# A twelve-stage attention kernel: weights, keys and mask loaded one stage earlier, and the mask's bias made by ScalarE

### What does this kernel compute?

```python
x = x + _L0_xattn_ref(_layernorm(x), ctx_1024, ...)
x = x + _L0_attn_ref(_layernorm(x), ...)
x = x + _L0_ffn_ref(_layernorm(x), ...)
x = x + _L1_xattn_ref(ctx_1024, _layernorm(x), mask_BxS2_bk1, ...)    # masked, projected attention
x = x + _L1_attn_ref(_layernorm(x), ...)
x = x + _L1_ffn_ref(_layernorm(x), ...)                               # 8 experts
x = x + _L2_xattn_ref(_layernorm(x), ctx_1024, ctx_1024, ...)         # linear attention, small here
x = x + _L2_attn_ref(_layernorm(x), ...)                              # small
x = x + _L2_ffn_ref(_layernorm(x), ...)                               # 8 experts
x = x + _L3_xattn_ref(_layernorm(x), ctx_1024, ctx_1024, mask_BxSxS2_ik1)   # last attention to the context
...
def _L1_ffn_ref(x, wr, br, W1, b1, W2, b2):
    keys = jnp.einsum('btd,d->bt', x, wr) + br
    expert_idx = jnp.mod(jnp.floor(keys).astype(jnp.int32), W1.shape[0])
    out = jnp.zeros_like(x)
    for e in range(W1.shape[0]):
        h = jax.nn.relu(jnp.einsum('btd,df->btf', x, W1[e]) + b1[e])
        y = jnp.einsum('btf,fd->btd', h, W2[e]) + b2[e]
        out = jnp.where((expert_idx == e)[..., None], y, out)
    return out

def _L3_xattn_ref(queries, keys, values, mask):
    ...
    sim = jnp.einsum('bhqd,bhkd->bhqk', q, k) / jnp.sqrt(jnp.float32(d_head))
    bias = NEG_BIAS * (1.0 - mask.astype(sim.dtype))[:, None]
    sim = sim + bias
    weights = jax.nn.softmax(sim, axis=-1)
    ...
```

### Which lines change?

The stages get on-chip tiles that outlive them, so that a stage's loads can be issued in the stage before it, with semaphores handed on from one to the next.

- The first context chunk, its statistics and the three projection weights of the masked projected attention are loaded at the end of the feed forward before it. GpSimd no longer normalizes half of the first chunk; VectorE does both halves.
- The first two experts of both dense feed forwards are loaded in the stage before. Inside the loop a slot's first matrix is reloaded once its first products are done, and the second matrix later, when the expert is done.
- The weights of the two small stages are loaded at the end of the earlier feed forward.
- The last attention's keys are two tiles, one for each group. The first is filled with ones in the earlier feed forward, after the gate is made, and loaded in the small linear attention; the second is filled with ones in the later feed forward, after its gate, and loaded at the start of the last attention. Several of the last attention's tiles lie where the experts' weights were.
- The mask of the last attention is loaded by SyncE, 4 pieces in the small linear attention and 10 in the small chunked attention, with 4 slots, and ScalarE makes the bias there.

```diff
+class FirstParts:
+    def __init__(self, s, A):
+        self.A = A
+        s.hand_on(A, "raw_in", "mean_in", "rstd_in", "wq_in", "wk_in", "wv_in")
+    def sp(self, sp):
+        A = self.A
+        raw, mean, rstd, weights = first_parts(A)
+        sp.dma_start(raw, A["ctxT"][:, :, 0:CH]).then_inc(A["sems"]["raw_in"], 16)
+        for name, dst in (("mean", mean), ("rstd", rstd)):
+            sp.dma_start(dst, A["ctx_" + name][0:CH].partition_broadcast(128)).then_inc(A["sems"][name + "_in"], 16)
+        for name, dst in zip(("wq", "wk", "wv"), weights):
+            sp.dma_start(dst, A["L1_xattn_" + name]).then_inc(A["sems"][name + "_in"], 16)
...
     def pool(self, pool):
         s = self.s
-        if self.norm_dram is not None:
-            self.norm_part(pool, 0, 0)
         self.pool_context(pool, 0)
...
# masked projected attention, SyncE and VectorE
-            pa.sp_raw(sp, 0)
-            pa.sp_norm(sp, 0)
-            pa.sp_weights(sp)
-            pa.sp_late_weights(sp)
             pa.sp(sp)
...
-            pa.norm_part(dve, 0, 1)
+            for c in range(DC):
+                pa.norm_part(dve, 0, c)
...
# small linear attention
-            sp.dma_start(wq[:, :, :], A["L2_xattn_wq"]).then_inc(s.sem("wq_in"), 16)
-            sp.dma_start(wd[:, :, :], A["L2_xattn_dense_w"]).then_inc(s.sem("wd_in"), 16)
-            load_rows(sp, s, A, [("g", g, "L2_xattn_ln_gamma"), ("b", b, "L2_xattn_ln_beta"), ("bd", bd, "L2_xattn_dense_b")])
+            keys.load_mask(sp, raw, keys.early)
             sp.wait_ge(s.sem("att"), DC)
...
             nx.act(act)
+            keys.act_keys(act, 0)
             nq.act(act)
+            keys.act_mask(act, raw, keys.early)
             ny.act(act)
...
# LastKeys
+        self.early = range(4)
+        self.late = range(4, NCH)
+    def act_keys(self, act, g):
+        A = self.A
+        for part, b in (("ctx_high", 0), ("ctx_low", 1), ("ctx_high", 2)):
+            act.dma_start(self.kst[g][b:128:4, :].bitcast(F32), A[part][32 * g:32 * g + 32, :]).then_inc(A["sems"][f"k_in{g}"], 16)
-    def pool_keys(self, pool):
-        for g in range(2):
-            pool.memset(self.kst[:, g, :].bitcast(F32), 1.0).then_inc(self.s.sem("k_ones"), 1)
+    def pool_keys(self, pool, g):
+        pool.wait_ge(self.s.sem("gate"), 1)
+        pool.memset(self.kst[g][:, :].bitcast(F32), 1.0).then_inc(self.s.sem("k_ones"), 1)
-    def pool_mask(self, pool, raw):
-        s = self.s
-        for n in range(NCH):
-            pool.wait_ge(s.sem(f"raw_in{n % 2}"), (n // 2 + 1) * 16)
-            pool.tensor_scalar(self.bias[:, n * CH:(n + 1) * CH], raw[:, n % 2, :], NEG, -NEG, ALU.mult, ALU.add).then_inc(s.sem("bias"), 1)
+    def load_mask(self, sp, raw, chunks):
+        s = self.s
+        for i, n in enumerate(chunks):
+            if i >= 4:
+                sp.wait_ge(s.sem("bias"), i - 3)
+            sp.dma_start(raw[:, i % 4, :], self.A["mask_ik1"][:, n * CH:(n + 1) * CH]).then_inc(s.sem(f"raw_in{i % 4}"), 16)
+    def act_mask(self, act, raw, chunks):
+        s = self.s
+        for i, n in enumerate(chunks):
+            act.wait_ge(s.sem(f"raw_in{i % 4}"), i // 4 * 16 + 16)
+            act.activation(self.A["key_bias"][:, n * CH:(n + 1) * CH], raw[:, i % 4, :], ACT.Copy, scale=NEG, bias=-NEG).then_inc(
+                s.sem("bias"), 1)
...
# last attention, SyncE and TensorE
             values(0)
             values(1)
+            for seg in range(NS):
+                keys(1, seg)
...
             def loaded(g, seg):
-                if g >= 2:
-                    pe.wait_ge(s.sem(f"k_in{g % 2}{seg}"), g // 2 * 48)
+                if g == 0:
+                    pe.wait_ge(s.sem("k_in0"), 48)
+                else:
+                    pe.wait_ge(s.sem(f"k_in{g % 2}{seg}"), (g // 2 + g % 2) * 48)
...
# small chunked attention
-            hd.sp(sp)
-            op.sp(sp)
+            first.sp(sp)
+            keys.load_mask(sp, raw, keys.late)
...
             act.activation(std[:, :], var[:, :], ACT.Sqrt).then_inc(s.sem("k_std"), 1)
+            keys.act_mask(act, raw, keys.late)
...
+class FirstExperts:
+    def sp(self, sp):
+        A = self.A
+        for j in range(2):
+            sp.dma_start(self.w1[:, j, :, :], A[self.prefix + "W1"][j:j + 1, :, :, :]).then_inc(A["sems"][f"w1_in{j}"], 16)
+            sp.dma_start(self.w2[:, j, :, :], A[self.prefix + "W2"][j:j + 1, :, :, :]).then_inc(A["sems"][f"w2_in{j}"], 16)
...
# DenseExperts.sp
-        for j in range(2):
-            self.load(sp, j, j)
-            if j == 0:
-                sp.dma_start(self.b1[:, :], A[p + "b1"]).then_inc(s.sem("b1_in"), 16)
-                sp.dma_start(self.b2[:, :], A[p + "b2"]).then_inc(s.sem("b2_in"), 16)
+        sp.dma_start(self.b1[:, :], A[p + "b1"]).then_inc(s.sem("b1_in"), 16)
+        sp.dma_start(self.b2[:, :], A[p + "b2"]).then_inc(s.sem("b2_in"), 16)
         with sp.Fori(0, self.E // 2 - 1) as it:
             for j in range(2):
+                e = it * 2 + (2 + j)
+                sp.wait_ge(s.sem("h_ps"), (it * 2 + (j + 1)) * (self.FC // 4))
+                sp.dma_start(self.w1[:, j, :, :], A[p + "W1"][bass.ds(e, 1), :, :, :]).then_inc(s.sem(f"w1_in{j}"), 16)
+            for j in range(2):
+                e = it * 2 + (2 + j)
                 sp.wait_ge(s.sem("expert_ps"), it * 2 + (j + 2))
-                self.load(sp, j, it * 2 + (2 + j))
+                sp.dma_start(self.w2[:, j, :, :], A[p + "W2"][bass.ds(e, 1), :, :, :]).then_inc(s.sem(f"w2_in{j}"), 16)
...
# earlier feed forward
             ex.sp(sp)
+            small.sp(sp)
...
             nx.act(act)
-            keys.act_keys(act)
...
-            keys.pool_keys(pool)
+            keys.pool_keys(pool, 0)
...
# later feed forward
-            for n in range(2):
-                keys.act_mask(act, raw, n)
             nx.act(act)
...
-            for n in range(2, NCH):
-                keys.act_mask(act, raw, n)
...
-            keys.pool_mask(pool, raw)
+            keys.pool_keys(pool, 1)
...
# feed forward before the masked projected attention, and the recurrent attention before the earlier dense feed forward
             load_rows(sp, s, A, [("nw", nw, "L0_ffn_norm_w")])
+            soon.sp(sp)
...
             sp.dma_start(wdn[:, :, :], A[PFX + "W_down"]).then_inc(s.sem("wdn_in"), 16)
+            first.sp(sp)
```

More of the change, by code:

```diff
@@ L29 @@
 NEG = 954.0 * 2 ** 20
-HELD = 3 * S2
+AHEAD = 8192
+SOON = 4 * CH + 3 * DC * 512
+SMALL = 2 * DC * D + 3 * D + 4 * DC * D
+KEYS = AHEAD + 2 * S2
+HELD = AHEAD + 3 * S2
 class Stage:
@@ L88, in sem, with hand_on, take_over @@
         return self.sems[name]
+    def hand_on(self, A, *names):
+        for name in names:
+            A["sems"][name] = self.nc.alloc_semaphore(f"{self.name}_ahead_{name}")
+    def take_over(self, A, *names):
+        for name in names:
+            self.sems[name] = A["sems"].pop(name)
     def block(self):
@@ L194, in pe_dense, with first_parts @@
     return mm
+def first_parts(A):
+    raw, mean, rstd = A["soon"][:, 0:2 * CH], A["soon"][:, 2 * CH:3 * CH], A["soon"][:, 3 * CH:4 * CH]
+    weights = A["soon"][:, 4 * CH:SOON].rearrange("p (w c e) -> p w c e", w=3, c=DC)
+    return raw.rearrange("p (c k) -> p c k", c=DC), mean, rstd, [weights[:, i, :, :] for i in range(3)]
+class FirstParts:
[10 more added lines that the diff above has]
+            sp.dma_start(dst, A["L1_xattn_" + name]).then_inc(A["sems"][name + "_in"], 16)
 class ProjectedAttention:
@@ L214, in __init__ @@
         E, P = self.E, self.P
-        self.raw = s.sb("raw", [128, DC, CH])
+        self.raw = s.sb("raw", [128, DC, CH]) if norm_dram is None else first_parts(A)[0]
         self.ctx = [s.sb(f"ctx_{i}", [128, 2, DC, CH], F32R) for i in ("high", "low")]
@@ L226, in __init__ @@
                   self.v[:, 1, :, :].rearrange("p t e -> p (t e)"))
-        self.wq_raw, self.wk_raw, self.wv_raw = (v[:, 0:DC * E].rearrange("p (c e) -> p c e", c=DC) for v in places)
+        if norm_dram is None:
+            self.wq_raw, self.wk_raw, self.wv_raw = (v[:, 0:DC * E].rearrange("p (c e) -> p c e", c=DC) for v in places)
+        else:
+            self.wq_raw, self.wk_raw, self.wv_raw = first_parts(A)[3]
         if side is not None:
@@ L230, in __init__ @@
         if norm_dram is not None:
-            self.mean, self.rstd = s.sb("mean", [128, CH]), s.sb("rstd", [128, CH])
+            _, self.mean, self.rstd, _ = first_parts(A)
             self.gain = s.sb("gain", [128, 2, DC])
@@ L1121, in stage_l1_xattn @@
     H = 8
-    with Stage(nc, "l1x", fast=2 * (2 * DC * CH + 2 * DC * H * 64 + H // 2 * T + 2 * CH + DC * T)) as s:
+    with Stage(nc, "l1x", fast=2 * (2 * DC * CH + 2 * DC * H * 64 + H // 2 * T + 2 * CH + DC * T), held=SOON) as s:
+        s.take_over(A, "raw_in", "mean_in", "rstd_in", "wq_in", "wk_in", "wv_in")
         lat, latT = s.sb("lat", [128, D]), s.sb("latT", [128, DC, T])
@@ L1189, in stage_l2_xattn @@
 def stage_l2_xattn(nc, A, x, ident):
```

(130 more changed lines are left out.)

4 lines of the change are left out of this document (removed).

### What does the profiler show before the change?

The page is one execution under the profiler, slowest core; times in us unless marked ns, Lnnn a source line. Parts: engine busy times, 40 slices in busy tenths (PEclk is TensorE's granted clock), DMA queues, the critical chain, the costliest instruction groups (busy, mean ns, idle before and its releaser), DMA issues. The chain is left out here.

```text
span 2948.8 us, 68628 instructions
## 1 busy us (share of the span) xinstructions
PE 2626.8 (89%) x25956; PEld 2228.8 (76%) x25956; DVE 1729.1 (59%) x4341; ACT 1364.3 (46%) x2569; POOL 695.1 (24%) x911
## 2 busy tenths in 40 slices
PE   7999999999999999977589999998555678999973
PEld 6888888888888888867468888887344557888862
DVE  4566656666566665666756555555643447666526
ACT  4555555555555555536445565654000014555541
POOL 1323123232132231220065544450020111010100
PEclk9999999999999999988789999999767689999985
DMA  4011111011110111007321111110363532444210
GB/s 156 17 49 39 51 52 45 20 52 39 51 51 14 52 39 39 14 23 274 106 91 64 64 64 64 59 42 2 124 248 142 197 128 90 135 130 130 71 35 20
DMA packets 64248, 227.22 MB, mean 77 GB/s; under 512 B 12012, under 2 KB 21952, under 8 KB 58368
## 3 DMA queue, kind: packets, MB, share of 16 engines
q1 hardware_dynamic: 59104, 198.39, 19.2%
q10 hardware_dynamic: 2528, 16.16, 1.4%
q0 software_dynamic: 2304, 8.39, 0.8%
HBM read 196.85 MB, written 26.05 MB: 76 GB/s over the span
## 5 line engine op out<-in xcount | busy, mean ns | idle before, releaser
L416 PE MATMUL l0x_psum<-l0x_fast 128*128 128x512 f32 x1764 | 433.6, 398 | 3.5 <-DVE l0x_fast L629 2.3
L416 PEld LDWEIGHTS l0x_psum<-l0x_fast 128*128 128x128 f32 x1764 | 324.4, 189 | 69.3 <-DVE l0x_fast L629 2.6
L551 ACT ACTIVATE l0x_sbuf<-l0x_sbuf 128x896 f32<-128x896 f32 x224 | 233.6, 1043 | 231.6 <-DVE l0x_sbuf L649 231.6
L1508 ACT ACTIVATE l3x_sbuf<-l3x_psum 128x512 f32<-128x512 f32 x392 | 221.1, 599 | 197.5 <-PE l3x_psum L1449 190.7
L1576 DVE CUSTOM_DVE_ANT_0 l3x_sbuf<-l3x_psum,key_bias,l3x_sbuf 128x896 f32<-128x896 f32 x224 | 249.5, 1150 | 91.5 <-PE l3x_psum L1431 76.7
L396 PE MATMUL l0x_psum<-l0x_fast 128*128 128x448 f32 x1344 | 293.9, 368 | 4.3 <-POOL l0x_fast L748 4.3
L396 PEld LDWEIGHTS l0x_psum<-l0x_fast 128*128 128x128 f32 x1344 | 253.4, 189 | 29.1 <-issue 4.4
L649 DVE CUSTOM_DVE_ANT_0 l0x_sbuf<-l0x_psum,l0x_sbuf 128x896 f32<-128x896 f32 x224 | 249.0, 1149 | 21.8 <-PE l0x_psum L431 21.7
L783 POOL TENSOR_TENSOR l0x_sbuf<-l0x_sbuf 128x2 f32<-128x2 f32 x112 | 32.2, 287 | 898.8 <-ACT l0x_sbuf L568 898.8
L635 DVE TENSOR_TENSOR l0x_fast<-l0x_psum,l0x_fast 128x448 fp32r<-128x448 f32 x224 | 136.8, 616 | 140.0 <-ACT l0x_fast L526 140.0
L1447 PE MATMUL l3x_psum<-l3x_fast,key_bias 128*128 128x256 f32 x784 | 208.2, 295 | 0.7 <-DVE l3x_fast L1586 0.7
(11 more groups left out here) (697 smaller groups left out, 5364.4 us busy)
## 6 DMA issues: line engine op xcount, KB each, us to landing
last_keys<-ctx_high SPq DMA_DIRECT2D x84, 224.0 KB, 3.0
l1f_sbuf<-in_L_ffn_W SPq DMA_DIRECT2D x16, 1024.0 KB, 7.8
l2f_sbuf<-in_L_ffn_W SPq DMA_DIRECT2D x16, 1024.0 KB, 8.6
l0x_sbuf<-in_ctxT SPq DMA_DIRECT2D x14, 896.0 KB, 6.2
l0x_sbuf<-in_ctx_rows SPq DMA_DIRECT2D x14, 896.0 KB, 4.3
ctx_high<-l0x_fast SPq DMA_DIRECT2D x14, 896.0 KB, 7.8
ctx_low<-l0x_fast SPq DMA_DIRECT2D x14, 896.0 KB, 10.3
l1x_sbuf<-in_ctxT SPq DMA_DIRECT2D x14, 896.0 KB, 4.9
```

Of the source, the lines that this page charges most:

```text
L416: mm = pe.matmul(ps[:, :], x[:, c, t * T:(t + 1) * T], weights[w][:, c, :], start=(j == 0), stop=(j == len(products) - 1))
L551: act.activation(self.p[:, (2 * m + a) % 4, 0:width], self.sm[:, a, 0:width], ACT.Exp, scale=-1.0, bias=self.negm[:, n % 2, 2 * pr + a:2 * ...
L1508: act.activation(p[:, u % R, :, :, :].rearrange("p h a t -> p (h a t)"), ps_t[slot["tiles", u]][:, :], ACT.Exp).then_inc(s.sem("p"), 1)
```

### How fast was the old version?

| what | value |
|---|---|
| time, median of 3 (range) | 2951.34 us (2949.74 to 2951.85) |
| profiled execution: own time, span | 2950.51 us, 2948.8 us |
| busy: TensorE, VectorE, ScalarE, GpSimd | 89%, 59%, 46%, 24% of the span |
| granted TensorE clock, mean | 0.93 of full speed |
| first 38 us of the masked projected attention (1462 to 1500 us) | TensorE busy 16.16 us, clock 0.61 |
| earlier feed forward, 2145 to 2250 us | TensorE busy 65.60 of 105 us, clock 0.80, DMA 252 GB/s |
| small linear attention, 2250 to 2277 us | TensorE busy 7.43 of 27 us, DMA 44 GB/s |
| small chunked attention, 2277 to 2313 us | TensorE busy 20.39 of 36 us, DMA 29 GB/s |
| later feed forward with the start of the last attention, 2313 to 2418 us | TensorE busy 74.31 of 105 us, clock 0.79, DMA 228 GB/s |
| expert loop of the later feed forward | 2325.64 to 2400.85 us |

### What happened to the run time?

The kernel now needs 1.8% less time.

The kernel with the change takes 2900.34 us (median of 4 runs, 2897.6 to 2902.22) against 2951.34 us before (median of 3, 2949.74 to 2951.85), which is 51.0 us less. The ratio on record is 0.9823 with a 95% interval of 0.981 to 0.9835: a gain of under 2%, clear of the noise. A fourth run of before came out at 12500.33 us and is left aside. The profiled execution after took 2897.6 us, the lowest of the four; its span is 2895.9 us, and TensorE's mean granted clock is 0.942 (before 0.934).

What follows compares the result with a forecast made beforehand. No single engine was taken to bound the kernel where the change acts: stages run one after another, waiting on a transfer or held engine. 18.8 + 13 + 13 + 8 - 5 = 48 us off 2951 gives 2903, 8 in 10 between 2893 and 2922.

Steps and rivals of the forecast that it cites:

- The clear was to give 18.8 us: Opening of the earlier dense feed forward: clearing one tile after the gate takes about 18.8 us off the path.
- The new clears, placed behind the gate, were to cost nothing: Both dense feed forwards: clears run where VectorE only reads PSUM, apart from one memset; the later one (10.5 us) is new.
- The two expert loops were to give 13 us each: Expert loops of both dense feed forwards: 17 us for the first pair, 15 for three others, 62 in all.
- The reason named first for the loops: Expert loops: first weights already there, named ahead of reloading each first matrix once read; together 13 us off each loop.
- The masked projected attention was to give 8 us: Masked projected attention: two normalizations in a row on VectorE, from about 1470, let the first key products start 8 us earlier.
- The linear attention was charged 5 us: Small linear attention: keys and mask now load beside its 5.99 us round trip through memory, charged at 5 us.
- ScalarE was to finish the mask within the next stage: After the small linear attention: ScalarE's mask work should fit the next stage; no time was charged for it.
- A slow case of about 2958 us: Whole kernel slower: both clears hold VectorE's memset 10.5 us each, round trip 15 us more, mask outlasts its stage by 25.

Runs made afterwards that it cites:

- the four experiments: From the changed kernel, singly: clear back at stage start, 2918.44 us; first weights in own stage, 2904.36; matrices reloaded together, 2919.23; keys loaded ahead of linear attention, 2899.74.

### Why was the prediction right: the clear and the reload, with some terms mis-sized?

The forecast was 2903 us and the kernel takes 2900.34, against 2951.34 before. The main causes are two. A long clear on GpSimd no longer holds a VectorE instruction that everything behind it waits for: with two clears put back at the start of the earlier feed forward, and nothing else changed, the kernel took 2918.44 us, 18.1 more. And the experts' first matrices are reloaded as soon as they are read, not when the whole expert is done: with a slot's two matrices reloaded together again, and nothing else changed, it took 2919.23 us, 18.9 more.

- **The clear was to give 18.8 us.** Right. VectorE's normalization step went from 19.27 to 0.41 us, and the first expert's product from 26.5 to 7.7 us after the stage's start. What could be seen ahead was that this instruction is not slow but held, since it ends with another engine's work. The Trainium skill, "SBUF — State Buffer", section "Who interferes with whom", says that VectorE, in the modes that use both ports, and GpSimd exclude each other for a whole instruction instead of sharing. The trace agrees, with 19.28 us beside two clears of 10.56 us each, and the step waited out both; in which mode it ran, no run shows.
- **The new clears, placed behind the gate, were to cost nothing.** Right: VectorE's memset, 0.06 us behind the clear, took 0.27 us, and the steps that read PSUM took 1.12 to 1.13 us for four, as they do without a clear. Beside the new clear in the later feed forward the same steps took 0.27 and 1.13 us.
- **The two expert loops were to give 13 us each.** The mechanism was right, the size too small: 17.0 and 16.3 us. A loop was put at 62 us and takes 57.9 and 58.9: the first pair takes 15.7 and 16.6 and not 17, the later ones 14.06 and not 15. The last pair of before, 15.5 us, on which the estimate leaned, still held a wait of 0.98 us.
- **The reason named first for the loops, that the first weights are there, carried little.** With the first two experts loaded in their own stage again and all else kept, the loops take 59.0 and 59.0 us and the kernel 2904.36 us, 4.0 more, of which the two stages show 2.3. The stage makes its norm and its gate for 7.7 to 11 us before it needs a weight, and that nearly covers the load: the start of the loop moved by 1.2 us in one stage and by nothing in the other. The gain was in the reload (11.1 and 10.0 us) and, by comparison with the trace of before and not by a run of its own, in the keys and mask that no longer load beside the loop (about 6 us in each).
- **The masked projected attention was to give 8 us.** It gave 6.2 in the trace after; in the traces of the four experiments, none of which edits this stage, it gave between 2.8 and 6.3. The first key products start 18.6 to 18.7 us after the stage in all five, 5.6 less than the 24.2 of before, so the forecast 8 was 2.4 too much. VectorE did both halves of the normalization from 1469.7, as forecast, but beside a subtraction on GpSimd (2.99 us) the last step of the second half took 2.37 us, where the first half's took 0.74, and the products still waited for GpSimd's next subtraction. That the first subtraction held this step is read from the trace alone. No run undid this part of the change by itself.
- **The linear attention was charged 5 us.** It lost 4.1. TensorE's wait for the round trip grew from 5.99 to 10.31 us; with the keys loaded ahead of the stage it is 6.04. The mask's loads alone do not lengthen it; what they add beside the keys is open. The Trainium skill, "DMA: Bandwidth & Descriptors", section "Issuing engines are not separate DMA queues", says that transfers issued by different engines run on the same 16 DMA engines and interleave. The trace agrees: the keys were on ScalarE's queue and the round trip on SyncE's, and the write took 7.23 us beside them and 2.99 without.
- **ScalarE was to finish the mask within the next stage.** Right: its last piece ends at 2265.74 and the stage's last step begins at 2271.12.
- **What the sum left out.** The last attention takes 438.9 us, not 436.1, and 438.4 to 438.9 in all five traces of kernels with the change. The forecast put nothing on it, although the second key group loads there now. Most of the difference gathers early: the third transpose that prepares a group's queries comes 53.9 us after the stage's start before and 56.3 us after, and in this stretch TensorE's granted clock is at its lower level (1.2 GHz) for longer. Why it is, is left open (below). The two stages behind it are 2.4 us longer, and the small chunked attention 2.2 us shorter; no run was made on either.
- **A slow case of about 2958 us was named: each clear holds a memset for 10.5 us, the round trip grows by 15 us more, the mask outlasts its stage by 25.** None of it came: the memsets took 0.27 us, the round trip grew by 4.3 us, and the mask was done before its stage ended. Put on top of the 2903 us, these prices give 2964 us.

That the sum came out so close is partly luck. By the traces the loops were 7.3 us better than forecast, the linear attention 0.9, and three stages with no term of their own (the small chunked and the recurrent attention and what stands ahead of the masked one) 3.7; against this the masked attention was 1.8 us short, and the last stages lost 5.2 us that the forecast had not charged.

### What carries over to other kernels?

Before putting a slow instruction down to its own work, look at what another engine does in the same stretch: a step that lasts almost fifty times its usual time and ends together with a long GpSimd instruction is probably held, and moving the other instruction, which was worth 18 us here, is the test. For weights that pass through a few slots, issue each reload when that buffer is last read, not when the whole item is done (about 19 us here); a first load before the stage pays only as far as the stage has no other work ahead of the first use (2.3 us here). A bulk load moved to a "quiet" stage is not free if that stage waits for a small transfer of its own.

### What did the runs show of the hardware?

**A held VectorE instruction waits out two GpSimd instructions in a row.** In the run with the clear put back the step was issued at 2140.76, during the first clear; that one ended at 2149.41, the second is shown from 2149.33 on, and the step still ended only with the second. Its small neighbours with one element per partition (0.16 to 0.27 us) went through beside the first clear, and in the changed kernel VectorE's memset of 128x256 (0.27 us) went through beside the clear that runs there.

**The clock at the start of the last attention.** The windows (us, then busy time and number of instructions of TensorE, its weight loads, VectorE, ScalarE and GpSimd, then the granted clock, the DMA share and GB/s) are of the kernel before, 20 to 35 us into the stage,

```profile
2424.87:2429.87 5.00, 4.63 (x22) 3.91 (x21) 4.70 (x9) 1.41 (x4) 0.00 (x0) 0.80 0.00 0
2429.87:2434.87 5.00, 3.10 (x18) 2.35 (x17) 3.98 (x8) 2.13 (x4) 0.69 (x4) 1.00 0.08 16
2434.87:2439.87 5.00, 4.04 (x43) 3.43 (x43) 2.72 (x5) 1.20 (x2) 0.90 (x4) 1.00 0.52 171
```

and of the kernel after, the same stretch of the stage:

```profile
2366.77:2371.77 5.00, 5.00 (x20) 4.32 (x20) 3.98 (x7) 1.32 (x3) 0.00 (x0) 0.57 0.00 0
2371.77:2376.77 5.00, 3.60 (x21) 2.69 (x19) 4.85 (x10) 2.19 (x4) 0.03 (x1) 1.00 0.02 3
2376.77:2381.77 5.00, 3.63 (x33) 2.95 (x34) 0.58 (x2) 0.65 (x2) 1.58 (x7) 0.66 0.61 185
```

Before, the clock rises to its higher level (2.4 GHz) in the first of these windows and stays. After, it rises about 2 us later and falls again, in a stretch where TensorE waits 1.92 us for GpSimd; before, it waits 1.97 us there and the clock stays. The second key group now loads in the first 20 us of this stage (291 and 260 GB/s in their two halves, 69 and 0 before). These loads alone do not make the later rise: with a slot's two matrices reloaded together again the same keys load there, and the clock rises between 20 and 22 us into the stage, where before it rose at 22; it still falls again, at 32 us, and the stage takes 438.4 us. What sets the rise and the fall was not tried.
